# GpSimd paces its indirect DMAs by a signal from each one, in place of a memset between them

## What was changed

After each indirect DMA the memset goes. Each indirect DMA gets a second semaphore, `engine_sem`, which is raised once its descriptors are written out and the transfer is begun, and GpSimd waits for the signal of the indirect DMA before it issues the next one. All 782 writes are paced in this way, the first 288 too. Two register loads (on ScalarE and SyncE) are written with another call.

```diff
-SPREAD_FROM = 18 * BATCH_TILES
-SPREAD = TILES - SPREAD_FROM
...
-        pause = address[:, 0:2 * P]
-        early_pause = part(small_flat, 0, (2 * P,), BF16)
...
 def gathers(pool, k, table, width, sources, free):
                 for u in range(U):
                     at = n * U + u
+                    if n or u:
+                        pool.wait_ge(sem("gathers_begun"), STEPS + at)
                     pool.indirect_dma_start(rows[:, r * U + u, 0:width], None, table,
-                                            bass.IndirectOffsetOnAxis(sources[:, at:at + 1], 0)).then_inc(rows_in[r], 16)
-                    pool.wait_ge(sem("paced"), SPREAD + ATT_FILLS + at)
-                    pool.memset(pause, 0).then_inc(sem("paced"), 1)
+                                            bass.IndirectOffsetOnAxis(sources[:, at:at + 1], 0),
+                                            engine_sem=sem("gathers_begun")).then_inc(rows_in[r], 16)
...
 def scatter_pool(pool, first, last):
                 for tile in range(n * U, min((n + 1) * U, TILES)):
+                    if tile:
+                        pool.wait_ge(sem("writes_begun"), tile)
                     pool.indirect_dma_start(d_adj, bass.IndirectOffsetOnAxis(address[:, tile:tile + 1], 0),
-                                            counts[:, tile:tile + 1], None).then_inc(adj_out[r], 16)
-                    if tile >= SPREAD_FROM:
-                        wait(pool, sem("paced"), tile - SPREAD_FROM)
-                        pool.memset(early_pause, 0.0).then_inc(sem("paced"), 1)
+                                            counts[:, tile:tile + 1], None, engine_sem=sem("writes_begun")).then_inc(adj_out[r], 16)
...
 def counts_act(act):
-                need, = registers(ACTIVATION, zero_need_row, m, 1, ZERO_GROUPS)
+                need = act.value_load(zero_need_row[0:1, ds(m, 1)], min_val=1, max_val=ZERO_GROUPS)
...
 def dense_sp(sp, j):
-                    parts, = registers(SP, parts_row, v, 1, TILE_PARTS)
+                    parts = sp.value_load(parts_row[0:1, ds(v, 1)], min_val=1, max_val=TILE_PARTS)
...
-        ATT_FILLS = STEPS
-
 def att_pool(pool):
                 for at in range(n * U, (n + 1) * U):
+                    if at:
+                        pool.wait_ge(sem("gathers_begun"), at)
                     pool.indirect_dma_start(rows[:, r * U + at % U, 0:KV], None, tab_kv,
-                                            bass.IndirectOffsetOnAxis(src_col[:, at:at + 1], 0)).then_inc(rows_in[r], 16)
-                    pool.wait_ge(sem("paced"), SPREAD + at)
-                    pool.memset(pause, 0).then_inc(sem("paced"), 1)
+                                            bass.IndirectOffsetOnAxis(src_col[:, at:at + 1], 0),
+                                            engine_sem=sem("gathers_begun")).then_inc(rows_in[r], 16)
```

## What the kernel has to compute

```python
edge_index = jnp.stack([src, dst])
h = jnp.maximum(_layernorm(x, axis=-1), 0.0)
x = x + _L0(h, edge_index, ...)      # two rounds: weighted segment_sum of x[src] into dst, then two dense products
h = jnp.maximum(_layernorm(x, axis=-1), 0.0)
x = x + _L1(h, edge_index, edge_attr_128, ...)  # attention, 8 heads: q[dst], k[src]+e, softmax by dst, segment_sum of v[src]+e
h = jnp.maximum(_layernorm(x, axis=-1), 0.0)
x = x + _L2(h, edge_index, ...)      # two rounds: mean of h[src] by dst, with dense products
h = jnp.maximum(_layernorm(x, axis=-1), 0.0)
x = x + _L3(h, edge_index, ...)      # three gates per edge from x[src], x[dst]: softmax, segment_sum into dst
return x
```

## Baseline

| what | value |
|---|---|
| time, median of 3 runs | 5648.41 us (5637.41 to 5651.16) |
| span of the profiled execution | 5646.7 us |
| busy: PE, DVE, ACT, POOL | 3944.3, 3064.8, 1355.6, 3366.4 us |
| chain that ended last: POOL, PE, issue, DVE, DMA | 51%, 29%, 10%, 6%, 3% |
| first and last write into `d_adj` begin at | 79.4 and 1199.9 us |
| first and last gather for attention begin at | 1804.9 and 3109.1 us |
| first and last gather for gates begin at | 4367.9 and 5583.6 us |
| granted clock of PE in 4380 to 5600 us, as a share of full speed | 0.59 |
| PE, DVE, POOL busy in 4380 to 5600 us | 917.73, 774.96, 1063.09 us |

### One profiled run, no edit

One profiled execution on the slowest core, in us unless ns is written; L12 is line 12 of the kernel. 1 busy time (PEld: TensorE's weight loads), 2 busy tenths in 40 slices (PEclk: granted clock), 3 DMA queues, 4 the chain that ended last, 5 costly groups with the idle time before them and its releaser, 6 DMA issues.

```text
span 5646.7 us, 94080 instructions
## 1 busy us (share of the span) xinstructions
PE 3944.3 (70%) x23907; PEld 3061.6 (54%) x23908; DVE 3064.8 (54%) x9503; ACT 1355.6 (24%) x3578; POOL 3366.4 (60%) x4762
## 2 busy tenths in 40 slices
PE   1000496779997666777777539999998777777774
PEld 0000263445666566766666536666666666666663
DVE  7887610113115578788788762123114666666667
ACT  0002100001002134544454350001001333333333
POOL 7778988860001888888888320000000888888887
PEclk6555698899998888988898769999999655555555
DMA  9961252345554666777776305564564333333332
GB/s 374 371 235 61 79 176 92 125 143 166 193 190 130 186 200 199 227 207 207 210 219 191 107 23 181 190 192 147 191 193 119 85 92 92 92 92 92 92 92 76
DMA packets 537362, 893.00 MB, mean 158 GB/s; under 512 B 92522, under 2 KB 392140, under 8 KB 530910
## 3 DMA queue, kind: packets, MB, share of 16 engines
q1 hardware_dynamic: 420894, 611.37, 33.6%
q0 software_dynamic: 106912, 224.30, 14.9%
q10 hardware_dynamic: 9376, 55.32, 2.7%
HBM read 732.14 MB, written 158.57 MB: 158 GB/s over the span
## 4 chain that ended last, share of the span: by engine, by line
POOL 51%; PE 29%; issue 10%; DVE 6%; DMA 3%; ACT 1%; DVEq 0%; POOLq 0%; ACTq 0%; SPq 0%
PE ps L828 22%; POOL work L380 14%; POOL d_adj L500 13%; POOL work L1300 12%; POOL address L383 5%; POOL address L1303 4%; POOL small L504 3%; PE ps L1019 2%; DMA d_adj<-logits,address 1%; PE ps L835 1%; POOL hw L2054 1%; DMA work<-tab_kv,src_col 1%; DVE acc L1474 1%; PE ps L1465 1%; PE ps L1009 1%
## 5 line engine op out<-in xcount | busy, mean ns | idle before, releaser
L380 POOL DMA_INDIRECT work<-tab_gate,src_col x832 | 799.9, 961 | 1169.2 <-DMA tab_gate<-logits 1024.2
L1300 POOL DMA_INDIRECT work<-tab_kv,src_col x832 | 857.4, 1031 | 741.6 <-PE ps L1019 571.4
L828 PE MATMUL ps<-hw 128*128 128x384 bf16 x5096 | 871.3, 332 | 94.4 <-DMA hw<-d_adj 55.3
L828 PE MATMUL ps<-hw,work 128*128 128x384 bf16 x5096 | 866.8, 331 | 76.9 <-DMA work<-d_adj 75.9
L500 POOL DMA_INDIRECT d_adj<-logits,address x782 | 803.4, 1027 | 171.9 <-issue 166.4
L873 DVE TENSOR_TENSOR work<-work,ps 128x128 f32 (+1 forms) x208 | 59.8, 288 | 1459.3 <-ACT work L860 1445.7
L828 PEld LDWEIGHTS ps<-hw 128*128 128x128 bf16 x5096 | 504.3, 99 | 434.4 <-DMA hw<-d_adj 57.9
L828 PEld LDWEIGHTS ps<-hw,work 128*128 128x128 bf16 x5096 | 504.8, 99 | 412.0 <-issue 93.6
L860 ACT ACTIVATE work<-ps 128x128 f32 x208 | 57.7, 278 | 1854.2 <-PE ps L828 1854.2
L1824 PE MATMUL ps<-logits,work 128*128 x1664 | 339.7, 327 | 212.3 <-ACT work L1792 212.3
L1824 PEld LDWEIGHTS ps<-logits,work 128*128 128x128 f32 x1664 | 322.5, 289 | 293.9 <-issue 293.9
(11 more groups left out here) (422 smaller groups left out, 7093.6 us busy)
## 6 DMA issues: line engine op xcount, KB each, us to landing
hw<-d_adj SPq DMA_DIRECT2D x104, 800.0 KB
work<-d_adj SPq DMA_DIRECT2D x104, 800.0 KB
d_adj<-acc SPq DMA_DIRECT2D x52, 1568.0 KB, 21.5
hw<-d_adj SPq DMA_DIRECT2D x104, 768.0 KB
work<-d_adj SPq DMA_DIRECT2D x104, 768.0 KB
work<-attr_dram SPq DMA_DIRECT2D x832, 64.0 KB
d_value<-work SPq DMA_DIRECT2D x208, 256.0 KB
hw<-d_keys ACTq DMA_DIRECT2D x49, 1024.0 KB
```

Source lines behind the costliest of these rows:

```text
L380: pool.indirect_dma_start(rows[:, r * U + u, 0:width], None, table, bass.IndirectOffsetOnAxis(sources[:, at:at + 1], 0)).then_inc(rows_in[ ...
L828: last = nc.tensor.matmul(at, adj_half[2 * s + hf][:, k, :], xs[:, b, :], start=b == 0, stop=b == BLOCKS - 1)
L1300: pool.indirect_dma_start(rows[:, r * U + at % U, 0:KV], None, tab_kv, bass.IndirectOffsetOnAxis(src_col[:, at:at + 1], 0)).then_inc(rows_ ...
```

## A guess before measuring

The prediction took GpSimd's unresting issue of indirect DMAs as the bound. Savings of 100 us (gates), about 70 (attention) and 36 (writes) made about 205 us, taken as 170, giving 5480 us, range 5320 to 5720 us.

## Measured

The edit saved 3.0% of the run time.

The changed kernel takes 5473.06 us (median of 4 runs, 5469.34 to 5475.17), where the kernel before took 5644.82 us beside it. The ratio is 0.9696, with a 95% interval of 0.9682 to 0.971, so it is faster by 3.0%, or 172 us. The profiled execution spans 5470.8 us, 175.9 us less than before.

The account below looks back on a forecast made before the run.

Parts of the forecast that it names:

- GpSimd's issue of indirect DMAs sets the pace of all three stretches: In all three stretches the change touches, GpSimd issues indirect DMAs without rest and holds the chain that ended last.
- the other engines have room: VectorE waits 337 us for gathered rows in the gates and 165 us in attention, so both stretches can run faster.
- the gap of about 0.38 us for every indirect DMA: Gap after the change, from 0.50 us, if the 0.26 us hand-over mostly overlaps the issue; 0.56 us if it adds.
- The writes: 494 writes lose 0.12 us each and 288 gain 0.08 us each: 36 us less net.
- Attention: Attention gathers: 100 us cut to about 70 us saved, for longer gathers and 40 us of waiting for buffers.
- the gates: Gate gathers: 0.12 us less for each of 832 gathers, 100 us saved.
- 35 us that were taken off for the other engines' waits: Total saving taken as 170 us instead of about 205, since faster gathers meet the other engines' waits more often.
- The way to the other side: Signal comes well after the instruction's end: gap 0.60 us, about 300 us more, time about 5950 us; chance of slower 0.30.

## Review

### Why the total was right and its terms were not

The main cause: the kernel became faster because the memset of 0.33 us behind each indirect DMA went, and with it 0.19 us of each gap (0.49 us to 0.30 us). About half of what that can bring was lost again, for the most part because at the first gather of every part (four gathers) the wait for the own signal stood on a separate instruction, which made that gap 0.75 us. With memset and signal both left out the kernel took 5293 us, 352 us under before. The change brought 172 us. With the two waits at a part's start written in the other order, and nothing else changed, it took 5337 us, so their order alone cost 136 us. (Some 395 gaps at 0.45 us are 178 us; longer gathers in the gates and longer waits for buffers in attention took the rest.) With the signal added and the memset kept it took 5753 us, 108 us more than before: the signal is no gain in itself.

Point by point:

- That GpSimd's issue of indirect DMAs sets the pace of all three stretches (writes, attention gathers, gate gathers) was right. They shortened by 95, 46 and 33 us, and the stretches between them stayed within 1.2 us.
- That the other engines have room was right. VectorE still waited 293 us for rows in the gates, and the gates' stretch shrank by 70 us more when a semaphore instruction put between the two waits had removed the gaps at part starts.
- The step that failed is the gap of about 0.38 us for every indirect DMA, taken from an ordinary GpSimd operation that waits for the one before it. No gap has that size. Where the indirect DMA itself carries the wait, the gap is 0.30 us, the same as with no signal at all: the hand-over is hidden in it. Where a separate instruction carries it, the gap is 0.75 us, in about 200 places of each gather stretch. Over four gathers that averages to (3 x 0.30 + 0.75) / 4 = 0.41 us, close to the estimate by chance.
- The terms were therefore off both ways. The writes, which have only the small gap, brought 95 us where 36 us were forecast: 494 writes at 0.19 us are 94 us, and the 288 early ones lost nothing; some longer gaps (8 us) and shorter writes (9 us) cancel. Attention brought 46 us instead of 70, and the gates 33 us instead of 100. For the gates, the idle time and memset between gathers fell from 417 to 371 us, but the gathers themselves grew from 800 to 813 us. The forecast terms came to 205 us, less 35 us that were taken off for the other engines' waits; the measured ones come to 174 us. The 170 us met the measured 172 us by luck, because these errors offset each other.
- The way to the other side, a signal that comes late for every indirect DMA with a time of about 5950 us, did not occur. By the semaphore events of the trace, the signal comes 0.01 us after the end of its indirect DMA, in all 2446 of the changed kernel. A late start shows at part starts and at every 104th indirect DMA.

What makes the 0.45 us beneath the order of the waits stays open. By the Trainium skill, Perfetto Trace Analysis, section DMA Instruction — SWDGE (GPSIMD), the sequencer goes on to the next instruction once an indirect DMA is pushed into a wait queue, where its semaphore wait is held. By the Trainium skill, Perfetto Trace Analysis, section Sequencer-only Instruction (DRAIN, etc), an instruction of the sequencer alone holds the fetch of the next one until its own wait is over. The runs show no wait queue as such, and the trace does not agree that the held fetch makes the difference: in either order the separate instruction ran 0.03 to 0.04 us after the end of the gather ahead, at nearly all of the part starts, and yet the gather followed 0.70 us behind it where that instruction held the wait for the signal, and 0.25 us where it held the wait for the buffer. A fetch that is held until that instruction is over would begin at the same moment in both.

The signal has one more price that nobody forecast. In all kernels with it, nearly every 104th indirect DMA began 1.7 us or more after the end of the one ahead, about 30 us in all, and in the kernel with neither memset nor signal there was no such gap. What causes these gaps was not tried. They count indirect DMAs and not GpSimd's instructions, as they stayed 104 indirect DMAs apart with a memset behind each one.

### What to carry to other kernels

A pause between indirect DMAs on GpSimd is paid where their issue sets the pace; a wait for the own signal that the indirect DMA itself carries added nothing to the gap of 0.30 us here, and one on a separate instruction ahead of it added 0.45 us. So where an indirect DMA has two waits, look at which of them stands on it as built, and try the one that is fulfilled last there. Ask first whether the pacing is worth its time: the kernel with neither memset nor signal was the fastest of all, at 5293 us. When a forecast's total comes out, compare its terms by stretch before trusting its mechanism.

### What the runs showed of the hardware

- Two indirect DMAs in a row stand 0.30 us apart, whether or not the second itself carries the wait for the signal of the first; a memset behind an indirect DMA starts at its end without a gap, and an indirect DMA behind a memset starts 0.16 us after it.
- The gathers for the gates took 961 ns on average with the memset, 977 ns in the changed kernel and 1001 ns with the gaps at 0.30 us, while their median fell from 955 to 946 ns. Those for attention did not grow: 1031, 1027 and 1021 ns. Why was not tried.
- The signal of an indirect DMA comes 0.01 us after its end in the profile, in all 2446 of the changed kernel; the last of a gate gather's data lands 1.7 us or more after that end.
- With a separate wait for the signal, the next gather begins 0.75 us after the end of the last one even where a 0.33 us memset stands between.
